# Graph attention on 8 cores: the first group of heads by fp32 matmuls of raw operands

## The edit

For group 0, q and k are each three fp32 matmuls of x and of the 128 weight columns as loaded, without splits, and the scores are fp32 matmuls of 32 rows per head, four into four banks at a time, with no stacks. ident products (`keep_warm`) stand ahead of and behind the projections. The biases and beta come in one packed load. Wq and Wk are split whole, later, for the other groups; the low part of Wk moves whole to GpSimd. The loads stand in another order, and Wv and the rest of adj no longer behind the stacks of group 0. The first bias takes two operations a tile instead of three. Shares of TensorE's queue move to later tiles, and the first PV products of group 0 to the start of group 1.

```diff
-    PE_Q = {1: (0, 1, 2), 2: (9, 10, 11), 3: (at(1, 3), at(1, 5), at(1, 7))}
+    PE_Q = {1: (0, 0, 2), 2: (12, 13, 14), 3: (at(1, 3), at(1, 5), at(1, 7))}
...
-    PE_K = {1: (2, 3, 4), 2: (11, 12, 13)} | {G: tuple(at(G - 2, t) for t in ((8, 9, 10) if G < 5 else (11, 12, 13))) for G in (3, 4, 5)}
-    HI_Q = {1: 3, 2: 12, 3: at(1, 8), 4: at(2, 6), 5: at(3, 6)}
-    LO_Q = {1: 3, 2: 13, 3: at(1, 9), 4: at(2, 7), 5: at(3, 7)}
-    HI_K = {1: 5, 2: 14, 3: at(1, 12), 4: at(2, 12), 5: at(3, 14)}
-    LO_K = {1: 5, 2: 15, 3: at(1, 13), 4: at(2, 13), 5: at(3, 15)}
+    PE_K = {1: (1, 1, 4), 2: (13, 14, 15)} | {G: tuple(at(G - 2, t) for t in ((8, 9, 10) if G < 5 else (11, 12, 13))) for G in (3, 4, 5)}
+    HI_Q = {1: 3, 2: 15, 3: at(1, 8), 4: at(2, 6), 5: at(3, 6)}
+    LO_Q = {1: 3, 2: at(1, 0), 3: at(1, 9), 4: at(2, 7), 5: at(3, 7)}
+    HI_K = {1: 5, 2: at(1, 1), 3: at(1, 12), 4: at(2, 12), 5: at(3, 14)}
+    LO_K = {1: 6, 2: at(1, 2), 3: at(1, 13), 4: at(2, 13), 5: at(3, 15)}
...
-    PE_V0 = ((5, 5, 6), (6, 7, 7), (8, 8, 9), (9, 9, 10))
-    DVE_V0 = (7, 8, 10, 11)
-    W_V = (1, 2)
+    PE_V0 = ((6, 6, 7), (7, 8, 8), (9, 9, 10), (10, 11, 11))
+    DVE_V0 = (8, 9, 11, 12)
+    W_V = 4
+    WARM = (9, 4)
...
-    PE_PV = (14, 6)
+    PE_PV, FIRST_PV = (14, 6), at(1, 0)
@@ sync: the loads
         load_columns(stage1, Wq, slice(0, P), wq_staged[0])
-        load_xT(0)
+        load_xT(0, 0)
         load_columns(wk_stage, Wk, slice(0, P), wk_staged[0])
-        for dst, src in ((bq_col, bq), (bk_col, bk)):
-            sp.dma_start(dst[:, :], src).then_inc(loads, 16)
-        sp.dma_start(beta_neg[:, :], beta.partition_broadcast(P)).then_inc(loads, 16)
-        load_adj(0, slice(0, 2), adj_first)
+        load_xT(0, 1)
+        load_xT(0, 2)
+        sp.dma_start(cols[:, :], columns).then_inc(loads, 16)
+        load_adj(0, slice(0, 1), adj_first[0])
         load_columns(stage1, Wq, slice(P, D), wq_staged[1])
         load_columns(wk_stage, Wk, slice(P, D), wk_staged[1])
-        sp.wait_ge(q_hi, 1)
-        for place in (0, 2):
-            for j in range(HG):
-                sp.dma_start(q_stack[0][place * HD:(place + 1) * HD, j, :].bitcast(F32),
-                             q_part[0][j * HD:(j + 1) * HD, :].bitcast(F32)).then_inc(q_stacked, 16)
+        load_adj(0, slice(1, 2), adj_first[1])
+        load_adj(0, slice(2, NT), adj_loaded[0])
         load_columns(wv_stage, Wv, slice(0, D), wv_staged)
         sp.dma_start(bv_row[:, :], bv.partition_broadcast(P)).then_inc(bv_loaded, 16)
-        load_adj(0, slice(2, NT), adj_loaded[0])
         stack(1, (q_side,))
@@ tensor
+        def project_first(h):
+
+            pe.wait_ge(xT_loaded[h], 16)
+            for stage, staged, to, done in ((stage1, wq_staged[0], ps_w[0], q_done),
+                                            (wk_stage, wk_staged[0], ps_w[1], k_done)):
+                if h == 0:
+                    pe.wait_ge(staged, 16)
+                last = nc.tensor.matmul(to[:, :], stage[:, h, 0:P], x_raw[:, h, :], start=(h == 0), stop=(h == DC - 1))
+                if h == DC - 1:
+                    last.then_inc(done, 1)
...
+        def first_scores(n):
+
+            wait(pe, masked, n * HG)
+            if n == 0:
+                pe.wait_ge(q_hi, 1)
+                pe.wait_ge(k_hi, 1)
+            for j in range(HG):
+                rows = slice(j * HD, (j + 1) * HD)
+                nc.tensor.matmul(score_bank(j)[:, :], q_first[rows, n * P:(n + 1) * P], k_first[rows, :],
+                                 start=True, stop=True).then_inc(s_done, 1)
+
+        def keep_warm(times):
+            for _ in range(times):
+                nc.tensor.matmul(ps_o[:, 0:P], ident[:, :], ident[:, :], start=True, stop=True)
...
-        for w, hi, lo, to, done in ((w_q, wq_hi, wq_lo, ps_w[0], q_done), (w_k, wk_hi, wk_lo, ps_w[1], k_done)):
-            pe.wait_ge(hi, 1)
-            project_qk(0, w, to, 0, order=(0, 2, 1))
-            pe.wait_ge(lo, 1)
-            project_qk(0, w, to, 2, order=(0, 2, 1))
-            pe.wait_ge(x_lo_dve, DC)
-            project_qk(0, w, to, 1, order=(0, 2, 1)).then_inc(done, 1)
         pe.wait_ge(ident_ready, 2)
+        keep_warm(WARM[0])
+        for h in range(DC):
+            project_first(h)
+        keep_warm(WARM[1])
@@ scalar
-        first_hi(w_q, stage1, slice(0, P), SCALE, wq_staged[0], wq_hi)
         for c in range(DC):
             split_x(0, c)
-        first_hi(w_k, wk_stage, slice(0, P), 1.0, wk_staged[0], wk_hi)
         act.wait_ge(consts, 3)
-        part_hi(0, ps_w[0], q_done, bq_col, q_part, q_stacked, q_hi)
-        first_hi(w_q, stage1, slice(P, D), SCALE, wq_staged[1], wq_rest_hi)
-        part_hi(0, ps_w[1], k_done, bk_col, k_part, k_stacked, k_hi)
-        place(0, k_part[0], k_hi, k_stack[0], 0)
-        place(0, k_part[1], k_lo, k_stack[0], 2)
-        first_hi(w_k, wk_stage, slice(P, D), 1.0, wk_staged[1], wk_rest_hi)
+        first_out(q_first, ps_w[0], q_done, bq_col, SCALE, q_hi)
+        first_out(k_first, ps_w[1], k_done, bk_col, 1.0, k_hi)
+        first_hi(w_q, stage1, SCALE, wq_staged, wq_hi)
+        first_hi(w_k, wk_stage, 1.0, wk_staged, wk_hi)
@@ vector, with mask(T) of each tile
+            if T == 0:
+                first_lo(w_q, stage1, SCALE, wq_hi, wq_lo)
+            if T == 2:
                 first_bias(1)
-            if T == W_V[1]:
-                first_lo(w_v, wv_stage, slice(0, D), 1.0, wv_hi, wv_lo)
+            if T == W_V:
+                first_lo(w_v, wv_stage, 1.0, wv_hi, wv_lo)
```

More of the change, by code:

```diff
@@ L67, in wait, with gnn_kernel, build @@
         eng.wait_ge(sem, value)
-def gnn_kernel(nc, x, xT, adj, adjT, Wq, bq, Wk, bk, Wv, bv, beta, WT_left, WT_right, WT_lin, b_lin, ln_a, ln_b,
+def gnn_kernel(nc, x, xT, adj, adjT, Wq, Wk, Wv, bv, columns, WT_left, WT_right, WT_lin, b_lin, ln_a, ln_b,
                ln_a0, ln_b0, out):
     with ExitStack() as ctx:
-        build(nc, ctx, x, xT, adj, adjT, Wq, bq, Wk, bk, Wv, bv, beta, WT_left, WT_right, WT_lin, b_lin, ln_a, ln_b,
+        build(nc, ctx, x, xT, adj, adjT, Wq, Wk, Wv, bv, columns, WT_left, WT_right, WT_lin, b_lin, ln_a, ln_b,
               ln_a0, ln_b0, out)
-def build(nc, ctx, x, xT, adj, adjT, Wq, bq, Wk, bk, Wv, bv, beta, WT_left, WT_right, WT_lin, b_lin, ln_a, ln_b,
+def build(nc, ctx, x, xT, adj, adjT, Wq, Wk, Wv, bv, columns, WT_left, WT_right, WT_lin, b_lin, ln_a, ln_b,
           ln_a0, ln_b0, out):
@@ L143, in build @@
     up_names = [[(f"up{u}_{t}", [P, N - t * P]) for t in range(NT)] for u in range(NB)]
-    (qs0, ks0), (aT0, *up0), (e_part_last,) = over(
-        [("q_stack0", stack_shape, F32R), ("k_stack0", stack_shape, F32R)],
+    first_parts, (qs0, ks0), (aT0, *up0), (e_part_last,) = over(
+        [("q_first", [P, N]), ("k_first", [P, N])], [("q_stack0", stack_shape, F32R), ("k_stack0", stack_shape, F32R)],
         [("aT0", [P, NT, N])] + up_names[0], [("e_part_last", [P, 2, NT, N], F32R)])
@@ L161, in build @@
     q_part, k_part = (q_hi_part, q_lo_part), (k_hi_part, k_lo_part)
+    q_first, k_first = first_parts
+    bq_col, bk_col, beta_neg = cols[:, 0:DC], cols[:, DC:2 * DC], cols[:, 2 * DC:2 * DC + 1]
     bias, v_sb = (bias0, bias1), (v0, v1)
@@ L181, in build @@
     xT_loaded, xn_loaded = [sem(f"xT_loaded{c}") for c in range(DC)], sem("xn_loaded")
-    adj_first, adj_loaded = sem("adj_first"), [sem(f"adj_loaded{u}") for u in range(NB)]
+    adj_first, adj_loaded = [sem(f"adj_first{n}") for n in range(2)], [sem(f"adj_loaded{u}") for u in range(NB)]
     a_loaded = [sem(f"a_loaded{u}") for u in range(NB)]
     ident_ready, consts, masks_ready, ones_ready = sem("ident_ready"), sem("consts"), sem("masks_ready"), sem("ones_ready")
-    wq_rest_hi, wq_rest_lo, wk_rest_hi, wk_rest_lo = (sem("wq_rest_hi"), sem("wq_rest_lo"), sem("wk_rest_hi"),
-                                                      sem("wk_rest_lo"))
     wq_hi, wq_lo, wk_hi, wk_lo, wv_hi, wv_lo = (sem("wq_hi"), sem("wq_lo"), sem("wk_hi"), sem("wk_lo"), sem("wv_hi"),
@@ L256, in build, with stacked_upto, lo_upto, score_bank @@
     ACT_WEIGHTS = (at(3, 10), at(3, 12), at(5, 2))
[L258 to L265, removed]
+    def stacked_upto(G):
+        return max(G, 0) * STACK_DMAS
+    def lo_upto(G):
+        return G
+    def score_bank(T):
+        if T < SUBS:
+            return ps_o if T % HG == HG - 1 else ps_s[T % HG]
+        return ps_s[T % 3]
     def group_graph(G):
@@ L294, in v_bank @@
     def v_bank(u, n):
-        return (ps_o, ps_w[0], ps_w[1], ps_o)[n] if u == 0 else ps_w[1]
+        return ps_w[n % 2] if u == 0 else ps_w[1]
     def slot_vals(k):
@@ L337, in _, with load_xT @@
     def _(sp):
-        def load_xT(u):
-            for c in range(DC):
-                sp.dma_start(x_raw[:, c, :], xT[u][c * P:(c + 1) * P, :]).then_inc(xT_loaded[c], 16)
+        def load_xT(u, c):
+            sp.dma_start(x_raw[:, c, :], xT[u][c * P:(c + 1) * P, :]).then_inc(xT_loaded[c], 16)
```

(155 more changed lines are left out.)

17 lines of the change are left out of this document (5 added, 12 removed).

## The computation

```python
# x (16, 512, 384), adj (16, 512, 512), 12 heads of 32
q, k, v = heads(x @ Wq + bq), heads(x @ Wk + bk), heads(x @ Wv + bv)
s = q @ k^T / sqrt(32) + beta * adj
p = softmax(where(adj > 0, s, -9e15))
x = layernorm(x + p @ v)
h = x
for l in range(2):                       # gated graph layers
    m_left, m_right = h @ W_left[l]^T, h @ W_right[l]^T
    u = (h @ m_left^T on and above the diagonal, h @ m_right^T below it) / sqrt(384)
    e = exp(u) * adj
    h = relu(norm((e / (sum(e) + 1e-10)) @ (h @ W_lin[l]^T + b_lin[l])) * ln_a[l] + ln_b[l])
out = layernorm(x + h)
```

## The kernel as it stood

| | |
|---|---|
| time, median of 3 runs | 334.45 us (334.37 to 335.66) |
| profiled execution, its own time | 333.38 us |
| its span, slowest core | 331.7 us (cores 329.8 to 331.7) |
| TensorE matmul busy | 300.1 us (90%) |
| VectorE busy | 244.4 us (74%) |
| ScalarE busy | 189.0 us (57%) |
| GpSimd busy | 107.3 us (32%) |
| chain that ended last | PE 68%, DVE 17%, issue 4%, ACT 3%, DMA 3%, SPq 2% |

### Its profile

How to read it: one execution, slowest core, us unless ns; L and a number is a source line. 1 busy time by engine, 2 the same in 40 slices (tenths; PEclk the granted TensorE clock), 3 DMA queues, 4 the chain that set the end, 5 groups by cost and what they waited for, 6 DMA issues and landing times.

```text
span 331.7 us, 5649 instructions; the slowest of 8 cores (329.8 to 331.7 us)
## 1 busy us (share of the span) xinstructions
PE 300.1 (90%) x1940; PEld 252.8 (76%) x1940; DVE 244.4 (74%) x591; ACT 189.0 (57%) x392; POOL 107.3 (32%) x116
## 2 busy tenths in 40 slices
PE   1759999999999969999999999999999999999940
PEld 0548977877787746677779869999799988989940
DVE  2688667887978798786747983578755586599796
ACT  3488888788978977787650544128411284025421
POOL 2025539950000920044041803930042000544255
PEclk9959999999999979999999999999999999999995
DMA  7564675695432249100018400200000000000112
GB/s 149 176 132 129 172 187 130 165 272 127 98 82 63 50 82 286 61 4 0 3 16 236 121 0 2 71 2 1 0 2 0 0 3 0 0 3 0 48 49 95
DMA packets 18140, 25.02 MB, mean 75 GB/s; under 512 B 3392, under 2 KB 11072, under 8 KB 18112
## 3 DMA queue, kind: packets, MB, share of 16 engines
q1 hardware_dynamic: 18112, 24.66, 28.6%
HBM read 14.95 MB, written 1.57 MB: 50 GB/s over the span
## 4 chain that ended last, share of the span: by engine, by line
PE 68%; DVE 17%; issue 4%; ACT 3%; DMA 3%; SPq 2%; POOL 1%; POOLq 0%; DVEq 0%; ACTq 0%
PE bank L627 13%; PE bank L475 12%; PE bank L442 8%; PE bank L652 7%; PE bank L696 7%; PE bank L491 6%; PE bank L468 6%; PE bank L678 4%; PE bank L449 3%; DMA x_raw<-in_xT 2%; DVE z L1178 1%; SPq L388 1%; DVE sm L1004 1%; DMA q_stack<-q_hi_part 1%; DVE z L1175 1%
## 5 line engine op out<-in xcount | busy, mean ns | idle before, releaser
L789 ACT ACTIVATE sm<-sm,least 128x512 f32<-128x512 f32 x96 | 69.5, 724 | 13.9 <-DVE least L1004 13.1
L1004 DVE CUSTOM_DVE_ANT_0 sm<-bank,bias 128x512 f32<-128x512 f32 x96 | 65.2, 683 | 13.3 <-PE bank L468 12.5
L475 PE MATMUL bank<-ident,sm 128*128 128x128 f32 x384 | 59.2, 277 | 4.1 <-DVE pT L1013 3.8
L475 PEld LDWEIGHTS bank<-ident,sm 128*128 128x128 f32 x384 | 46.3, 142 | 19.7 <-issue 8.3
L468 PE MATMUL bank<-k_stack,q_stack 96*128 96x512 f32 x96 | 42.7, 445 | 4.3 <-DMA q_stack<-q_hi_part 4.3
L442 PE MATMUL bank<-xs,weights 128*128 128x512 f32 x108 | 36.5, 460 | 7.8 <-ACT xs L766 7.8
L1013 DVE COPY pT<-bank 128x512 f32<-128x512 f32 x48 | 32.9, 686 | 12.5 <-PE bank L475 12.5
L797 ACT COPY pT<-bank 128x512 f32<-128x512 f32 x48 | 27.8, 578 | 13.3 <-PE bank L475 13.2
L442 PEld LDWEIGHTS bank<-xs,weights 128*128 128x128 f32 x108 | 22.2, 220 | 12.3 <-ACT weights L843 5.3
L627 PE MATMUL bank<-xs,weights 128*128 128x512 f32 x108 | 29.9, 409 | 1.1 <-DVE m_left L1081 0.6
L1406 POOL TENSOR_TENSOR m_ends<-m_left 128x384 f32<-128x384 f32 x4 | 4.1, 1018 | 81.8 <-DVE m_right L1081 81.8
(11 more groups left out here) (143 smaller groups left out, 583.3 us busy)
## 6 DMA issues: line engine op xcount, KB each, us to landing
q_stack<-q_hi_part SPq DMA_DIRECT2D x48, 64.0 KB, 2.0
k_stack<-k_hi_part SPq DMA_DIRECT2D x40, 64.0 KB, 2.3
aT<-in_adjT SPq DMA_DIRECT2D x2, 1024.0 KB, 8.4
x_raw<-in_xT SPq DMA_DIRECT2D x6, 256.0 KB, 3.5
y<-in_x SPq DMA_DIRECT2D x2, 768.0 KB, 8.8
q_stack<-q_lo_part SPq DMA_DIRECT2D x20, 64.0 KB, 2.7
bias<-in_adj SPq DMA_DIRECT2D x2, 512.0 KB, 7.1
bias<-in_adj SPq DMA_DIRECT2D x1, 1024.0 KB, 8.7
```

The lines of the kernel that those rows point to most:

```text
L475: last = nc.tensor.transpose(ps_t[T % 2][:, m * P:(m + 1) * P], sm[:, T % RING, m * P:(m + 1) * P], ident[:, :])
L789: nc.scalar.activation(tile, tile, ACT.Exp, bias=least[:, T % RING:T % RING + 1], scale=-1.0, accum_out=sums[G % 2][:, n, j:j + 1]).then_i ...
L1004: nc.vector.tensor_tensor_reduce(out=sm[:, T % RING, :], in0=ps_s[T % 3][:, :], in1=bias[u][:, t // HG, :], scale=1.0, scalar=BIG, op0=ALU ...
```

## Measured

Change in run time: +0.69%.

The changed kernel took 336.40 us (median of its five undisturbed executions, 336.02 to 338.69), against 334.56 us before in the same rounds (eight, 333.68 to 335.69). The ratio is 1.0069, with an interval of 1.0036 to 1.0101: slower by some 2 us (1.2 to 3.4 us by the interval). Executions in which the cores of one die ran at a lower clock are left out of every time here, and such cores out of every median over cores; in experiment 4 only one execution was left, so that run is read by the other six cores of its trace.

The account below looks back on a forecast made before the run. A serial start was taken to bound the kernel where the change acts; the first score 6 to 7.5 us earlier, not all lasting, was counted as 6.5 us net, giving 328.0 us, range 324.5 to 332.5.

Parts of the forecast that it names:

- The start: Group 0 up to the first score: predicted at 12.4 to 14.3 us instead of 20.00, 6 to 7.5 us earlier.
- two fp32 products: Behind the last chunk of x: two 512-column products, 0.93 us each, 1.9 the pair, up to 3.8 at half clock.
- Wv's high part: Cast of Wv, before at 23.85 us: no longer issued behind the stacks, it should come some 5 us earlier.
- Row tiles side by side: Group 0 scores; rival: four 32-row products run serially, 11 us more, about 339 us; slower by over 0.5% overall: 0.07.
- whatever brings group 0 forward should come off the end: From the first score on, waits run almost wholly on TensorE, so an earlier group 0 should shorten the kernel.
- Net gain of 6.5 us: Whole kernel: gain counted from a first score 6 to 7.5 us earlier, not all of which need last.
- Under a microsecond a block: First four scores wait for each whole block of masks, costing VectorE under a microsecond a block.

Follow-up runs that it names:

- experiment 4: Changed kernel with the second graph's first v product moved from tiles 18-20 to 20-22, its eviction from 21 to 22; one undisturbed execution, 337.75 us.

## Looking back

### Why the prediction was wrong

**The main cause.** A kernel 6.5 us faster was forecast, and it came some 2 us slower. The change brings the first tile 6.2 us forward, is 2.5 us ahead at tile 17, and loses 5.3 us where group 0 hands over to group 1. It moves the q and k projections of group 2 and their evictions two to three tiles later in the queues, leaves the splits of the second graph's x where they were, and moves the v product behind them by one tile only (`PE_V`, from tiles 17 to 19 to tiles 18 to 20; the diff as printed above leaves this line out). TensorE then stands 2.96 us at tile 18 for the low part of k, which VectorE makes at that same tile, and works at half clock behind it. At tile 24 it is 2.8 us behind, and that lag stays. Moving only the waiting v product two tiles on (and its eviction by one) turned that lag into a lead of 1.4 us at tile 24. The later tiles alone, put into the kernel before, made the same stops and cost 7 us: 341.4 us, ratio 1.0209 (1.0185 to 1.0233).

**The start: the time right, one term by luck.** It was said that the first score would come at 12.4 to 14.3 us instead of 20.00. It came at 13.86 us in the slowest core, and the first mask was 6.2 us earlier in the median. The last chunk of x came at 9.3 us, as said (9.2). But two fp32 products were to follow it, 1.9 us, or 3.8 at half clock. Four followed, since the pair of the second chunk had not started sooner either: they start at 9.29, 10.25, 11.11 and 11.97 us and end at 12.83, 3.54 us at the full clock. Each took 0.86 us, close to the 0.93 that was estimated. So the time falls into the range only because the range had room for a half clock that did not come. Wv's high part came 1.7 us earlier (22.14 us against 23.85), where some 5 was said; nothing waited for its load.

**Row tiles side by side: the rival that did not come.** The strongest way to a slower kernel was put at four score products run one after another, 11 us more. They took 1.07 us for four, where four of 0.86 in a row would be 3.4, a factor of 3.2. The Trainium skill, "TensorE: Matmul & The Clock Gate", Part 3, gives 3.07 for four row tiles of 512 columns; the trace agrees. The time did come out slower, but by another way.

**The step that failed: "whatever brings group 0 forward should come off the end".** It was read from a chain of before that ran almost wholly on TensorE. But that chain left TensorE for 3.3 us at the hand-over, from 47.58 to 50.92 us, and its piece at 48.90 us is the low part of this same k. It was made there at tile 15, two tiles ahead of the v product at 17, and the v product did not wait for it. The change has both at tile 18, and the prediction did not look at this pair. Nor did it look at ScalarE's wait at tile 13 for a projection now at tile 15. The chain of the changed kernel is off TensorE for 7.5 us there, and the hand-over, between tiles 17 and 24, costs 5.3 us (from 2.5 us ahead to 2.8 behind).

**"Net gain of 6.5 us": mis-sized even without the stops.** A part of the lead in tiles was work put off: at tile 16 the kernel is 5.4 us ahead, with the 1.9 us of PV products (the products with v) still to do that before had done at tile 14. At tile 17, with them done, it is 2.5 us ahead. Another part went at tiles 3 to 5, where the lead fell from 7.6 us (tile 2) to 3.4. The block of four scores waits for all four masks, and VectorE came late: TensorE idled 2.96 us ahead of 21.44 us (2.9 to 3.5 us in the eight cores) and then ran the block in 2.09 us, against 1.14 at the full clock. "Under a microsecond a block" was held to be the price of that wait. With the waiting v product and the splits of x both moved later, the kernel took 333.4 us, ratio 0.9982 (0.9959 to 1.0004). By the ratio that is 0.6 us faster, 1.4 us at the end of its interval, which holds no change at all too; 6.5 was said. It is no measure of the start by itself, since one more stop of TensorE, 1.6 us, came in with the moved splits.

**ScalarE's stop: a part, whose size is open.** The 3.76 us that ScalarE stands at tile 13 looked like the root. Moving the splits alone took off 2.1 us (334.3 us, ratio 1.0006), and TensorE still waited 2.4 us for the low part of k. With the v product moved and the stop left in, tile 24 was as early as with both moved (1.4 and 1.2 us ahead). But the two kernels each have a wait of their own: 1.45 us for a copy from ScalarE's late queue in the one, 1.6 us for the moved splits, which a q projection needs at tile 19, in the other. So the stop is not the root, and what it costs by itself was not measured. Evicting q and k of group 2 sooner, the stop left in, gave 333.3 us in the median (ratio 1.0004, 0.9969 to 1.0039), the clock 1.00 in the window of 46 to 56 us.

**What stays open.** No run gets rid of every stop at the hand-over, so what the start is worth there is not known. Of the 8.0 us that the later tiles cost in the kernel before, 3.4 stay when the splits and the v product are both moved later (338.1 us); in this run too TensorE waits 1.7 us for the moved splits, and the rest was not taken apart. A lead that passes the hand-over is not safe either. With the v product alone moved, it went from 1.4 us at tile 24 to 0.1 us behind at tile 95; ScalarE waited up to 3.8 us for stack DMAs near tile 40. In the changed kernel itself, the slowest core lost 1.4 us in the same place, behind a wait of 2.89 us for stack DMAs issued late. No run changed these DMAs. The starved stretch at tiles 3 to 5 was read from the trace only.

### What to carry to other kernels

In a kernel whose queues are written by hand, a lead at the front is worth what the queues behind it let through: for every entry that a change moves, list who makes what it waits for and at which place, and count a producer and its waiter at the same place as a stop. Do the same for the entry that is to cure a stop: here the splits moved away from one wait made another, of 1.6 us. Measure a lead in work done and not in tiles started, since work put off looks like a gain until it is due; and count the same kinds of instructions when two windows are compared. A short stop of TensorE is priced with the half clock behind it: here cores with a mean clock of 0.67 to 0.69 over the 10 us around a stop of 3 us lost 5.7 to 5.9 us, those with 0.83 lost 4.6.

### What the runs showed of the hardware that was not expected

VectorE's operation for the first bias took 0.42 us at 11.26 us of the changed kernel, and 1.67 us for the same shape at 18.10, while GpSimd worked on the low part of Wk. The timeline of the changed kernel:

```profile
11.26 0.42 DVE L1063 TENSOR_SCALAR oT<-bias 128x512 f32<-128x512 f32 x1
...
16.80 2.67 POOL L1446 TENSOR_TENSOR weights<-att,weights 128x1152 fp32r<-128x1152 f32 x1 [14.12 <-ACT weights L864]
...
18.10 1.67 DVE L1063 TENSOR_SCALAR oT<-bias 128x512 f32<-128x512 f32 x1
```

GpSimd's operation ended at 19.47 us and VectorE's at 19.77. This 1.25 us stands right ahead of the fourth mask, and so in the starved stretch. The Trainium skill, "SBUF — State Buffer", section "Who interferes with whom", states that VectorE in a two-port mode, which a tensor_scalar can enter, and GpSimd lock each other out of a shared port pair for a whole instruction; the two ends above agree with it.
